# A four-layer graph network kernel: layer 0's prologue and epilogue moved into its pipeline, the r gate's state summed in two products, and a whole-pair product for the bias b2

**Trace summary.** One profiled execution on the slowest core, in us unless ns is written; L12 is line 12 of the kernel. 1 busy time (PEld: TensorE's weight loads), 2 busy tenths in 40 slices (PEclk: granted clock), 3 DMA queues, 4 the chain that ended last, 5 costly groups with the idle time before them and its releaser, 6 DMA issues. The chain is left out here.

```text
span 785.6 us, 19469 instructions
## 1 busy us (share of the span) xinstructions
PE 713.2 (91%) x4770; PEld 614.1 (78%) x4770; DVE 657.4 (84%) x3043; ACT 470.6 (60%) x1464; POOL 245.3 (31%) x565
## 2 busy tenths in 40 slices
PE   2899999999998888898888999998889999999997
PEld 1689888988887777777777787877778788888884
DVE  3899999999956887888888888888887577788866
ACT  1689999999974443444444444434443476666664
POOL 3455566665534410020001100000000365555542
PEclk9999999999999999999999999999995899999999
DMA  8423322332234774333334432333321223333323
GB/s 219 140 86 97 105 85 83 91 87 83 82 26 125 127 112 121 109 83 96 94 97 127 113 89 86 105 86 103 102 62 45 76 62 91 106 107 109 108 68 95
DMA packets 117830, 76.40 MB, mean 97 GB/s; under 512 B 28984, under 2 KB 108348, under 8 KB 117348
## 3 DMA queue, kind: packets, MB, share of 16 engines
q1 hardware_dynamic: 116280, 73.79, 34.4%
q0 software_dynamic: 1440, 1.38, 1.4%
HBM read 53.78 MB, written 21.33 MB: 96 GB/s over the span
## 5 line engine op out<-in xcount | busy, mean ns | idle before, releaser
L1106 PE MATMUL bank<-xh,w_t 128*128 128x128 f32 (+1 forms) x642 | 135.2, 298 | 4.7
L723 ACT ACTIVATE rg<-bank,bias 128x64 f32<-128x64 f32 x128 | 40.3, 315 | 153.4 <-PE bank L1106 153.4
L1106 PEld LDWEIGHTS bank<-xh,w_t 128*128 128x128 f32 x642 | 98.6, 197 | 21.8 <-DVE xh L991 20.9
L629 POOL TENSOR_TENSOR rs<-mv,epsc 128x2 f32<-128x2 f32 x96 | 19.5, 203 | 234.0 <-DVE mv L1045 233.7
L1106 PE MATMUL bank<-terms,w_t 128*128 128x64 f32 x254 | 56.0, 303 | 28.3 <-DVE terms L984 27.3
L1106 PEld LDWEIGHTS bank<-terms,w_t 128*128 128x128 f32 x254 | 39.3, 195 | 49.6 <-DVE terms L984 49.0
L596 POOL DMA_DIRECT2D bdiag<-an_scr x36 | 22.0, 617 | 173.8 <-DVE xh L1017 157.6
L632 POOL TENSOR_TENSOR rs<-rs,mhalf 128x2 f32<-128x2 f32 x96 | 71.5, 744 | 7.5
L1005 DVE TENSOR_TENSOR wide<-first,xh 128x384 f32<-128x384 f32 (+3 forms) x126 | 65.4, 519 | 4.6 <-DVE xh L991 0.3
L744 ACT ACTIVATE hc<-bank,bias 128x64 f32<-128x64 f32 x128 | 40.2, 314 | 46.6 <-PE bank L1106 44.1
L1106 PE MATMUL bank<-w_s,w_t 128*128 128x128 f32 x384 | 59.9, 292 | 6.6 <-DVE w_s L920 5.0
(11 more groups left out here) (144 smaller groups left out, 2140.0 us busy)
## 6 DMA issues: line engine op xcount, KB each, us to landing
first<-c_scr SPq DMA_DIRECT2D x15, 320.0 KB, 3.5
first<-c_scr SPq DMA_DIRECT2D x15, 288.0 KB, 4.1
first<-in_adj_dram SPq DMA_DIRECT2D x64, 64.0 KB, 1.8
at_scr<-slots SPq DMA_DIRECT2D x64, 64.0 KB, 1.6
ae_scr<-slots SPq DMA_DIRECT2D x64, 64.0 KB, 1.7
an_scr<-first SPq DMA_DIRECT2D x64, 64.0 KB, 1.7
bdiag<-ae_scr SPq DMA_DIRECT2D x32, 128.0 KB, 2.2
bdiag<-at_scr SPq DMA_DIRECT2D x32, 128.0 KB, 2.4
```

The lines of the kernel that those rows point to most:

```text
L629: g.tensor_tensor(rs[:, :, 0:1], mv[:, :, 1:2], epsc[:, 0:2].rearrange("p (a b) -> p a b", b=1), ALU.add).then_inc(q_ve[i], 1)
L723: a.activation(rg[:, :], bR[:, col:col + T], ACT.Sigmoid, bias=bias[:, 2:3]).then_inc(s_r2, 1)
L1106: return mm(out_, l, r, start=start, stop=True, skip_group_check=True)
```

**Timings so far.**

| what | value |
| --- | --- |
| time, median of 3 runs (lowest, highest) | 787.04 us (786.72, 792.23) |
| the profiled execution: own time / span of its trace | 787.38 us / 785.6 us |
| PE busy | 713.2 us, 91% |
| PEld (weight loads of PE) busy | 614.1 us, 78% |
| DVE busy | 657.4 us, 84% |
| ACT busy | 470.6 us, 60% |
| POOL busy | 245.3 us, 31% |
| granted TensorE clock, mean | 0.983 |
| DVE busy from 650 to 700 us | 39.75 of 50 us |

**Computes.**

```python
# _layernorm(x) = (x - mean) / sqrt(var + 1e-5)
h = jnp.maximum(_layernorm(x, axis=-1), 0.0)
x = x + _L0_gnn_ref(h, adj, ...)     # GRU over the 64 graphs evolves the weight W
h = jnp.maximum(_layernorm(x, axis=-1), 0.0)
x = x + _L1_gnn_ref(h, adj, ...)     # 128 sequential node steps, all graphs at once
h = jnp.maximum(_layernorm(x, axis=-1), 0.0)
x = x + _L2_gnn_ref(h, adj, ...)     # relu(((1+eps) h + adj h) W1 + b1) W2 + b2
h = jnp.maximum(_layernorm(x, axis=-1), 0.0)
x = x + _L3_gnn_ref(h, adj, ...)     # layer norm, adj product, W_rel, W_root

# L0, for each graph in turn (W is the carried state)
score = x @ pool_p / p_norm
vals, idx = jax.lax.top_k(score, k)
xin = x[idx] * jnp.tanh(vals)[:, None]
r = sigmoid(xin @ W_ir.T + b_ir + W @ W_hr.T + b_hr)
z = sigmoid(xin @ W_iz.T + b_iz + W @ W_hz.T + b_hz)
n = tanh(xin @ W_in.T + b_in + r * (W @ W_hn.T + b_hn))
W = (1.0 - z) * n + z * W
out = A @ (x @ W)

# L1, for each node i in turn
x_par = einsum('bj,bjd->bd', norm_adjT[:, i], h)
r, z = sigmoid(split(x @ W_ioux.T + b_ioux + x_par @ W_iouh.T + b_iouh))
hc = tanh(x @ W_coux.T + b_coux + (x_par * r) @ W_couh.T + b_couh)
h[:, i] = z * x_par + (1.0 - z) * hc
```

**Patch.** Six things change in the code.

1. x is loaded in twos and fours from inside the SP pipeline, the first two graphs ahead of all; layer 0's weights are issued on ACT's queue; the biases and layer 1's weights follow in the SP pipeline. Turning and copying weights and biases are steps of the pipeline now (iterations 4 and 7).
2. The two clears of `bdiag` change engines (DVE now clears the near part, POOL the far part).
3. The coefficient band is loaded for eight graphs at a time; `coef_turns` has lag 10 instead of 13, and the DVE copy is a step of lag 10 in the pipeline.
4. The last four turns alternate between two banks, and fewer unread products are issued.
5. The r gate's state product becomes two: `gru_kept` multiplies z * W (`zw_s`), `gru_state` multiplies (1 - z) * n (`m_s`) and waits for `m_done` rather than for `w_ready`. The n and z gates multiply the summed state as before.
6. `bias2` is one product of the identity with b2 broadcast over 256 columns for a pair, in place of a one-row product of 128 columns for each graph.

```diff
-            sp.dma_start(x_res[:, 0:PRO, :], ...).then_inc(s_xload[0], 16)
-            for i, name in (...six weights...):
-                w(w_nat[:, i:i + c, :], d[name].rearrange("(c p) k -> p c k", p=P))
...
-            pipeline(sp, T, [(6, store_at), (2, load_adj), (0, load_rest), (6, store_adjn)])
-            for u in range(UN):
-                sp.wait_ge(s_anout[u], 16 * (T // UN))
-            band = bass.AP(an_scr.tensor, 1, [[N * N, T], [N + 1, N - 1], [1, BAND]])
+            def load_band(t, q, u, w):
+                if t not in BAND_LAST:
+                    return
...
+            sp.dma_start(x_res[:, 0:2, :], x[0:2, :, :].rearrange("t n d -> n t d")).then_inc(s_xfirst, 16)
+            pipeline(sp, T, [(6, store_at), (2, load_adj), (2, load_x4), (6, store_adjn), (4, load_biases), (5, load_weights2), (8, load_band)])
...
+            a.dma_start(p_bc[:, :], d["L0_gnn_pool_p"].partition_broadcast(P)).then_inc(s_pload, 16)
+            act.wait_ge(s_xfirst, 16)
+            weights(w_nat[:, W_IH:W_IH + 3, :], "L0_gnn_W_ih", s_wload[0])
+            weights(w_nat[:, W_HH:W_HH + 3, :], "L0_gnn_W_hh", s_wload[0])
...
-            pe.wait_ge(s_wload, 16 * NW)
-            pe.wait_ge(s_const, 8)
-            for i in range(13):
-                ins = turn(banks[i // 4][:, (i % 4) * P:(i % 4 + 1) * P], w_nat[:, i, :], ident[:, :])
...
+            def turn_weights1(t, q, u, w):
+                if t != 0:
+                    return
+                pe.wait_ge(s_wload[0], 16 * 3)
+                for i in range(7):
...
             def gru_state(t, q, u, w):
-                need(pe, w_ready, t + 1)
-                add(bR[:, 0:P], w_t[:, W_HH, :], w_s[:, u % 2, :]).then_inc(r_ps, 1)
+                if t == 0:
+                    pe.wait_ge(w_ready, 1)
+                    add(bR[:, 0:P], w_t[:, W_HH, :], w_s[:, 0, :]).then_inc(r_ps, 1)
+                else:
+                    pe.wait_ge(m_done, t)
+                    add(bR[:, 0:P], w_t[:, W_HH, :], m_s[:, :]).then_inc(r_ps, 1)
+                pe.wait_ge(w_ready, t + 1)
                 add(bN[:, P:2 * P], w_t[:, W_HH + 2, :], w_s[:, u % 2, :]).then_inc(n_ps, 1)
                 add(bZ[:, 0:P], w_t[:, W_HH + 1, :], w_s[:, u % 2, :]).then_inc(z_ps, 1)
+            def gru_kept(t, q, u, w):
+                if t > 0:
+                    pe.wait_ge(zo_done, t)
+                    add(bR[:, 0:P], w_t[:, W_HH, :], zw_s[:, :])
...
             def turn_h(t, q, u, w):
-                need(pe, ht_sb, t)
+                if t >= LAST_TURNS:
+                    need(pe, pre_done, T)
+                need(pe, ht_sb, t if t <= LAST_TURNS else t - 1)
...
-                turn(bW[:, P:2 * P], h_b[:, u, :], ident[:, :])
+                bank = turn_bank(t)
+                turn(bank[:, P:2 * P], h_b[:, u, :], ident[:, :])
...
-                    unread(4 if t >= T - 6 else 2)
+                    unread(2)
-            pipeline(pe, T, [(8, gru_state), ..., (7, gru_in(bN, pre_done, W_IH + 2)),
-                             (13, coef_turns), (14, drain)])
+            pipeline(pe, T, [(8, gru_state), ..., (7, gru_in(bN, pre_done, W_IH + 2)), (7, gru_kept),
+                             (10, coef_turns), (14, drain), (4, turn_weights1), (7, turn_weights2)])
...
-                    unread((3 if k in (0, 1, BLK - 2, BLK - 1) else 2) - filled if n > 0 else 10)
+                    unread((3 if k in (0, 1, BLK - 2, BLK - 1) else 2) - filled if n > 0 else 6)
...
-            def bias2(t):
+            def bias2(t, p):
...
-                add((banks[2], banks[6])[p % 2][:, j * P:(j + 1) * P], ones[0:1, :], b2_bc[0:1, :], j == 0)
+                add((banks[2], banks[6])[p % 2][:, 0:2 * P], ident[:, :],
+                    b2_bc[:, :].rearrange("p (a n) -> p a n", a=1).to_broadcast([P, 2, P]), True)
```

More of the change, by code:

```diff
@@ L26 @@
 GB = P // BLK
-PRO = 24
+LATE = 23
 RING = 2 * UN
@@ L128, in graph_layers @@
         diag = sb("diag", [T, N])
-        ones = sb("ones", [P, P])
         junk = sb("junk", [P, 2, P])
@@ L148, in graph_layers @@
         near_cols = o
+        CLEARED = near_cols
         first = sb("first", [P, 52 * T])
@@ L179, in graph_layers @@
         s_const = sem("const_ready")
-        s_wload, s_wload3 = sem("weights_loaded"), sem("stage3_weights_loaded")
-        s_xload = [sem("x_head_loaded"), sem("x_rest_loaded")]
+        s_wload, s_wload3 = [sem("weights1_loaded"), sem("weights2_loaded")], sem("stage3_weights_loaded")
+        s_bload, s_pload = sem("biases_loaded"), sem("pool_vector_loaded")
+        s_xload = [sem(f"x_loaded{i}") for i in range(3)]
+        s_xfirst = sem("x_first_loaded")
         s_wt_ps = sem("w_turned")
@@ L211, in graph_layers, with turn_bank @@
         bR, bZ, bN, bAT, bSB, bXA, bW, bO = banks
+        LAST_TURNS = T - 4
+        def turn_bank(t):
+            return bN if t >= LAST_TURNS and t % 2 == 0 else bW
         def ring(w):
@@ L267, in graph_layers @@
         s_ctp, s_cts, s_cst = sem("coef_turned"), sem("coef_copied"), sem("coef_stored")
+        s_band = sem("coef_band_loaded")
+        BAND_LAST = tuple(range(BLK - 1, T, BLK))
+        WT_COPIES = 5
         s_near = [sem(f"near_adj{e}") for e in range(2)]
@@ L363, in graph_layers @@
         HT_BANKS = (bAT, bSB, bW)
-        X_LOADS = (T - PRO) // UN
-        NW, NW3 = 17, 7
+        NB, NW3 = 9, 7
         block = ctx.enter_context(nc.Block())
@@ L383, in _ @@
[L383 to L397, removed]
-                    load_late()
+            def load_four(c):
+                some = slice(c * UN, (c + 1) * UN)
+                sp.dma_start(x_res[:, some, :], x[some, :, :].rearrange("t n d -> n t d")).then_inc(s_xload[c % 3], 16)
@@ new lines, in load_x4, with load_biases @@
+            def load_x4(t, q, u, w):
+                if t == 1:
+                    sp.dma_start(x_res[:, 2:UN, :], x[2:UN, :, :].rearrange("t n d -> n t d")).then_inc(s_xload[0], 16)
+                    load_four(1)
+                if t % UN == 3 and t // UN + 2 < T // UN:
+                    load_four(t // UN + 2)
+                if t == LATE:
+                    load_late()
+            def load_biases(t, q, u, w):
+                if t != 0:
+                    return
+                c0 = 0
+                for name in ("L0_gnn_b_ih", "L0_gnn_b_hh", "L1_gnn_b_ioux", "L1_gnn_b_iouh", "L1_gnn_b_coux",
+                             "L1_gnn_b_couh", "L2_gnn_b1", "L3_gnn_ln_gamma", "L3_gnn_ln_beta"):
+                    c = d[name].shape[0] // P
+                    sp.dma_start(b_nat[c0:c0 + c, :], d[name].rearrange("(c p) -> c p", p=P)).then_inc(s_bload, 16)
+                    c0 += c
@@ L400, in load_late, with load_weights2 @@
+            def load_weights2(t, q, u, w):
+                if t != 0:
+                    return
+                for i, name in ((W_IX, "L1_gnn_W_ioux"), (W_IH1, "L1_gnn_W_iouh"), (W_CX, "L1_gnn_W_coux"),
+                                (W_CH, "L1_gnn_W_couh")):
+                    c = d[name].shape[0] // P
+                    sp.dma_start(w_nat[:, i:i + c, :], d[name].rearrange("(c p) k -> p c k", p=P)).then_inc(s_wload[1], 16)
             def load_late():
@@ L427, in store_adjn @@
                 sp.dma_start(dst, an_s[:, u, :]).then_inc(s_anout[u], 16)
-            pipeline(sp, T, [(6, store_at), (2, load_adj), (0, load_rest), (6, store_adjn)])
-            for u in range(UN):
-                sp.wait_ge(s_anout[u], 16 * (T // UN))
-            band = bass.AP(an_scr.tensor, 1, [[N * N, T], [N + 1, N - 1], [1, BAND]])
-            sp.wait_ge(s_wt_sb, 5)
-            sp.dma_start(coef[:, 0:(N - 1) * BAND].rearrange("b (n i) -> b n i", i=BAND), band).then_inc(s_cts, 16)
+            def load_band(t, q, u, w):
+                if t not in BAND_LAST:
+                    return
+                t0 = t + 1 - BLK
+                sp.wait_ge(s_wt_sb, WT_COPIES)
+                for i in range(UN):
+                    sp.wait_ge(s_anout[i], 16 * ((t + 1) // UN))
+                band = bass.AP(an_scr.tensor, t0 * N * N + 1, [[N * N, t + 1 - t0], [N + 1, N - 1], [1, BAND]])
+                sp.dma_start(coef[t0:t + 1, 0:(N - 1) * BAND].rearrange("b (n i) -> b n i", i=BAND), band).then_inc(s_band, 16)
+            sp.dma_start(x_res[:, 0:2, :], x[0:2, :, :].rearrange("t n d -> n t d")).then_inc(s_xfirst, 16)
+            pipeline(sp, T, [(6, store_at), (2, load_adj), (2, load_x4), (6, store_adjn), (4, load_biases), (5, load_weights2), (8, load_band)])
             def load_near(e):
@@ L470, in load_states @@
                     sp.dma_start(h32(s)[p0 + q0:p0 + q1, :, :].rearrange("p g d -> p (g d)"), src).then_inc(s_h32, 16)
-            sp.wait_ge(s_cts, 17)
+            sp.wait_ge(s_cts, 1)
             sp.dma_start(c_scr[:, :].rearrange("(c p) b -> p c b", p=P), cf_turned).then_inc(s_cst, 16)
@@ L546, in _, with pool_norm @@
                    allow_small_or_imprecise_dtypes=True).then_inc(s_const, 1)
[L547 to L551, removed]
```

(133 more changed lines are left out.)

**Estimate beforehand.** The prediction took TensorE to bound the last stage and, after the split, the recurrence, with loads and serial chains bounding layer 0's ends. 787.0 - 20 - 11 - 4.5 - 4 - 2 = 745.5 us; predicted 746, 80% range 734 to 761.

**After the run.** Faster: a run takes 5.3% less time than it did.

The changed kernel takes 745.94 us (median of 4 runs, 743.49 to 746.46) against 786.88 us (784.28 to 792.23): the ratio is 0.9465, with a 95% interval of 0.9412 to 0.9519. The profiled execution took 746.46 us, the span of its trace is 744.7 us.

What follows compares the result with a forecast made beforehand.

Steps and rivals of the forecast that it cites:

- the term for the bias product: Last stage, bounded by TensorE: one 256-column bias product a pair saves 13 to 25 us over 32 pairs, counted as 20.
- up to 0.62 us: Last stage: claimed real cost of the one-row bias product per graph, against 0.42 us before the next product starts.
- its range of 0.40 to 0.80 us a pair: Last stage: claimed saving per pair from one 256-column bias product of 0.44 us.
- expecting VectorE to take some back: Last stage: VectorE, 80% busy there, may take back some of the bias product's saving; no separate size given.
- The start: Before layer 0: first x and adjacencies go ahead, weights are turned inside the pipeline; 11 of 13.5 us counted as saved.
- The end of layer 0: Serial copy, store and load of coefficients: turning three iterations earlier saves about 1.3 us each; 4.5 with shorter turns.
- The small part counted for shorter last turns: End of layer 0: shorter turns are included in the 4.5 us counted there, without a separate size.
- The recurrence: Layer 0's steps of 3.09 us: split r gate shortens the chain to about 2.7 us, but TensorE becomes the bound.
- the steady steps: Recurrence, 55 steps: only 0.05 to 0.09 us a step is left to gain, 4 us in all.
- the last ones: Recurrence, last eight steps: engines have less to do, so the chain's 0.3 us counts, 2 us in all.
- about 3.0: Recurrence: time in us TensorE needs per step after the split adds a product of 0.22 us.
- the 0.23 us of idle time: Recurrence before the change: all that TensorE idles in a period of 3.09 us.

**Why the prediction was right.**

The forecast of 746 us met the measured 745.94 us. That it met it so closely is partly luck: the term for the bias product was 3.3 us too small, a loss of 2.2 us in the node steps was not forecast at all, and the other terms together were 1.7 us too large.

The main cause of the outcome is the b2 product of the third part (reference layers 2 and 3). It was forecast at 20 us and gave 23.3 us of the 40.9 us by which the span fell (175.0 to 151.7 us). With the one-row product put back alone, the changed kernel took 769.7 us and its third part 174.9 us. The prediction had taken the other products of a graph, at 0.11 us for each 128 columns, from the graph's 2.05 us, and read that a one-row product of 128 columns costs up to 0.62 us, although it lasts 0.42 until the next product starts. That was right: with one full-height product for each graph, which costs 0.22 us, a pair took 4.18 us instead of 4.95, and the kernel 745.3 us. The term was mis-sized because the prediction took the middle of its range of 0.40 to 0.80 us a pair, expecting VectorE to take some back. It took back almost nothing: the pair fell by 0.79 us (4.95 to 4.16). There was not much room left, since VectorE is now busy 47.56 of 50 us there.

Even 23.3 us is a little low for this product, because the granted clock at the start of the third part differs between the traces. In the first 10 us of that part it was 0.65 in the changed kernel. Three other kernels with the same third part took 149.4, 149.5 and 150.5 us for it, with 1.00, 1.00 and 0.78 there. The last of them against the one with the one-row product put back (174.9 us at 0.78) gives 24.4 us, near the 25 us that 32 pairs at 0.79 us make.

The reason for the price was not in the prediction. A product of one row and 256 columns lasts 0.63 us until the next starts, a full-height one 0.43, and the pair with it takes 4.56 us, 0.39 more than without: an extra for each one-row product, whatever its columns. In the trace the weight loads into and out of it do not run ahead, where those of full-height products start 0.11 us before their product. The Trainium skill, page "TensorEngine Tiling (Array Packing)", section "Key Properties", says that changing the tiling mode drains TensorE. If the one-row product counts as such a change, which the trace doesn't name, the traces agree with it, since the weight loads on neither side run ahead of their products. The 64-row turns at the end of layer 0 look alike: in the changed kernel the product behind them starts together with its weight load.

```profile
214.19 0.52 PEld L1273 LDWEIGHTS bank<-below,ident 128*128 128x128 f32 x4
214.19 0.71 PE L1273 MATMUL bank<-below,ident 128*128 128x128 f32 x4
```

That the extra comes from a tiling mode is argued, not shown; that it comes with the one-row product and goes with the full-height one is shown.

The start was forecast at 11 us and gave 10.1: the first state product moved from 27.4 to 17.3 us. With x of 24 graphs loaded first again it moved back by 6.1 us, and the kernel took 752.0 us. So small first loads, in the order in which they are needed, are the larger half.

The end of layer 0 was forecast at 4.5 us and gave 4.1. The reason given, a serial chain of turn, copy, store and load of the coefficients, was the right one: with the turns three iterations later alone, all of it was lost (14.4 us from the last state to the first use of a coefficient, against 10.4, and 14.5 before). The small part counted for shorter last turns did not appear: they gave 0.1 us with the late turns, and beside the early ones they were not tried.

The recurrence was forecast at 4 us in the steady steps and 2 us in the last ones, 6 in all, and gave 5.6 between its first and last state. The argument was that the split takes the addition off the cycle but adds a product of 0.22 us to TensorE, so that TensorE becomes the bound at about 3.0 us. The trace shows just that: 3.02 us a step and no idle time. With the r gate's product whole again, its weight load waits 0.19 us for the sum, the 63 steps take 6.4 us more and the kernel takes 751.2 us. A look at the chain alone, which shortens by 0.4 us, would have promised 25 us. The two parts of the sum were off: the first 55 steps gave 4.4 us, 1.0 of it in the first four, and the last eight gave 1.1, about half of what was forecast.

The "about 3.0" does not follow from the 0.23 us of idle time that the prediction named: 3.09 - 0.23 + 0.22 is 3.08. The room was larger than that. In the kernel before, the load that waited for the sum started together with its product, and the six records took 0.77 us until the next product, where six at 0.11 take 0.66:

```profile
152.89 0.94 PE L1106 MATMUL bank<-w_s,w_t 128*128 128x128 f32 x6
153.66 0.27 PE L1118 MATMUL bank<-ident,score 128*128 128x128 f32 x1
```

In the changed kernel, where nothing waits, the load starts 0.11 us ahead of its product, and that time is gained as well.

Not forecast was that the node steps (reference layer 1) got slower, by 2.2 us, although almost nothing in them changed. The granted clock accounts for it. Windows of the changed kernel (us; busy time and instructions of each engine, granted clock, share of DMA, GB/s):

```profile
230.00:240.00 10.00, 8.74 (x54) 7.49 (x55) 8.38 (x33) 4.35 (x15) 10.00 (x17) 0.91 0.58 116
240.00:250.00 10.00, 10.00 (x49) 10.00 (x49) 7.63 (x29) 3.00 (x11) 2.00 (x1) 0.50 1.00 144
...
250.00:262.00 12.00, 11.36 (x68) 10.27 (x67) 9.10 (x38) 5.07 (x17) 3.76 (x2) 0.78 0.52 81
```

At a granted clock of 0.50, the lower of its two levels (1.2 GHz), a node step took 3.84 us (from one `rg`, the activation that makes its r gate, at 243.29 to the next at 247.13), where the kernel before, at full clock, took 2.85 us for the same step (261.79 to 264.64). The same five steps, from the seventh `rg` to the twelfth, can be compared in all eight traces. With a granted clock of 1.00 they took 14.94 us in each of three kernels, the kernel before among them; with 0.89 they took 15.5 to 15.7 us in four; with 0.56 they took 18.50 us in the changed kernel. DMA was 85 to 99% busy in all of them, so it does not explain the difference. These five steps alone lost 3.6 us, and the steps behind them took 1.4 us less than before. TensorE was 99% busy until 209 us in the changed kernel, at full clock, and 87% busy from 230 to 240 us, where the clock began to fall; why it falls where it does wasn't tried.

**What to carry to other kernels.**

Read the price of an instruction from the distance between its neighbours' starts, not from its own duration: the one-row product, shown as 0.48 us, cost about 0.6 us ((4.95 - 4.18) / 2 + 0.22) where a full-height one costs 0.22. On a TensorE that had no idle time, the bias row was better multiplied at full height. When a dependency is cut with extra work on another engine, ask what that engine has left: here 0.4 us came off the cycle and 0.07 us off the steady step. At both ends of a pipeline, put first what the slowest serial chain needs (its first loads, its last turns), and let the rest follow. When a part that was not touched gets slower, compare its granted clock, stretch by stretch, before looking for a cause in the code.

**What the hardware showed that was not expected.**

- A product of one row cost about 0.39 us more than one of 128 rows, with 128 columns as with 256, and the weight loads on both sides of it did not run ahead of their products.
- Reading the 128 columns of b2 twice through a stride of zero cost nothing extra: 256 columns took 0.43 us, twice the 0.22 us of 128 columns.
- The mean granted clock of the four runs of the changed kernel was 0.967 to 0.981, with the shortest time, 743.49 us, at the highest clock. The stretches in which it fell differ between kernels whose code there is the same: at the start of the third part it was 0.65 in one and 1.00 in others, and five identical node steps took 14.94 us at 1.00 and 18.50 us at 0.56.
